# Ten weight buffers, loads six slots ahead, and the last two slots normalised by VectorE

## The chip, the core and the metric

The kernel runs on one core of a Trainium2 chip. The metric is the time of one execution on the device in microseconds; three executions before the change took 618.8, 619.45 and 624.15 us (median 619.45).

## What is computed

The reference is one transformer layer on x of shape (8, 512, 128), float32: differential causal attention with 16 heads, then a top-1 mixture of eight experts. Only the second half is touched by the change:

```
x = layernorm(x + attention(x))
route = softmax(x @ router_w + router_b); e = argmax(route)
a, g = split(x @ w1[e], 2)            # w1[e]: 128 x 1024
y = (silu(a) * g) @ w2[e] * max(route) # w2[e]: 512 x 128
out = layernorm(x + y)                # each token through one expert
```

## The kernel before, in words

**Attention (up to about 483 us).** Eight batches of 512 tokens pass through 32 phases. The probabilities of a phase are written by ScalarE into one large tile, work (128 partitions x 9216 floats). TensorE multiplies them with the values in ten pieces per phase (pv); the semaphore s_pv counts these pieces. After the last piece nothing reads work any more.

**Sorting.** GpSimd scatters every batch's normalised tokens by indirect DMA to the table x_sorted in memory, ordered by expert (sort, line 1219). The experts of the slots and their first rows are computed by VectorE on the chip, in three groups: slots 0 to 4 after batch 5, slots 5 and 6 after batch 6, slots 7 to 22 after the last batch (last_experts and last_rows, lines 1527 and 1547). FIRST = [0, 5, 7] holds the first slot of each group.

**The expert slots.** There are NSLOT = 23 slots. A slot has one expert and 256 rows (slots 0 to 15, WIDE = 2 blocks of 128) or 128 rows (slots 16 to 22, WIDE = 1). For slot j the steps are:

- SyncE: weights(j) (line 607) loads w1 and w2 of the slot's expert, 128 x 1536 floats (786 KB), to wbuf[j % 4] after down(j - 4) is done; then it loads the slot's rows from x_sorted into xs (part of the tile xr, line 639) after mix(j - 4) has read the buffer. Both are issued on SyncE's one queue, in program order. For slots 0, 5 and 7 the loads wait in addition for the group's experts (s_es), and the rows for their offsets (s_base) and for the scatters of the batches (s_scat).
- TensorE: turn_x(j) (line 856) transposes the rows; VectorE copies them to xst (take_x, line 1660). hidden(j) (line 867) is the up-projection: four blocks f, each a gate half and a value half. down(j) (line 884) is the down-projection.
- ScalarE: silu(j) (line 1054). VectorE: gate(j) multiplies (line 1692), mix(j) (line 1666) adds the residual and takes mean and variance.
- GpSimd: spread(j) (line 1276) makes the reciprocal root and the shift; ScalarE's normalise(j) (line 1044) writes ynorm[j % 2] once the scatters of slot j - 2 have landed; GpSimd's scatter(j) (line 1268) sends the rows to the output by indirect DMA, one per block.

**The order around the change.** Every engine runs its list in order. TensorE's order from slot 6 on is: hidden(6), turn_x(7), down(5), and then for each j from 7: hidden(j), turn_x(j + 1), down(j - 1). ScalarE does silu(j), then normalise(j - 2), then silu(j + 1). GpSimd does spread(j), then scatter(j - 1). SyncE does weights(j), then the rows of slot j; ahead of slot 4 it issues eight paddings of 390 KB (line 625). The first four slots' weights are loaded before the attention ends, and with no wait for a slot.

Of the kernel before, what the change touches and what calls it, by code (L numbers as in the profile page):

```python
# [18 lines left out]
P = 128  # L19
# [89 lines left out]
SORTED_ROWS = NX * REGION + PAD  # L109

RING = 4

XW = E + 2

# [98 lines left out]
def build(nc, xT, x, wq, wv, wo, lam, rms, router_w, router_b, w12, c_rope, c_sign, c_ident, c_mask, c_tri, c_iota,  # L213
          c_rows, c_pad, out):
    with ExitStack() as ctx:
        def sb(name, shape, dt=F32):
            return ctx.enter_context(nc.sbuf_tensor(name, shape, dt))
# [4 lines left out]
        def sem(name):  # L222
            return ctx.enter_context(nc.semaphore(name))
# [133 lines left out]
        xr_flat = xr[:, :, :].rearrange("p i t -> p (i t)")  # L357
        xs = xr_flat[:, 0:XS].rearrange("p (n a d) -> p n a d", n=RING, a=SLOT // P)
        xst = xr_flat[:, XS:XS + 2 * SLOT].rearrange("p (n t) -> p n t", n=2)
        sa = sb("sa", [P, NF, SLOT])  # L360
        u_s = sb("u_s", [P, 2, NF, SLOT])
        ymix, ynorm = (sb(name, [P, 2, SLOT // P, E]) for name in ("ymix", "ynorm"))
# [73 lines left out]
        s_wg = [sem(f"s_wg{i}") for i in range(RING)]  # L436
        s_xs = [sem(f"s_xs{i}") for i in range(RING)]
        s_xturn = sem("s_xturn")
        s_xst = sem("s_xst")
# [4 lines left out]
        s_ln = sem("s_ln")  # L444
        s_rs2 = sem("s_rs2")
        s_norm = sem("s_norm")
        s_outs = [sem("s_outs0"), sem("s_outs1")]

        block = ctx.enter_context(nc.Block())
# [4 lines left out]
        def wait(eng, s, n):  # L454
            if not isinstance(n, int) or n > 0:
                eng.wait_ge(s, n)
# [92 lines left out]
        def _(sp):  # L549
# [57 lines left out]
            def weights(j):  # L607

                if j in FIRST:
                    sp.wait_ge(s_es, FIRST.index(j) + 1)  # L610
                wait(sp, s_y, j - RING + 1)
                c = COLUMN[j]
                row = sp.value_load(es_i[0:1, c:c + 1], min_val=0, max_val=(NX - 1) * P)
                sp.dma_start(wbuf[:, j % RING, :], w12[bass.ds(row, P), :]).then_inc(s_wg[j % RING], 16)

            for j in range(RING):
                weights(j)
# [1 line left out]
            for j in range(NSLOT):  # L619
                if j == RING:  # L620
                    sp.wait_ge(s_pad, 1)
                    sp.wait_ge(s_spare, 16)
                    for e in range(NX):
                        row = sp.value_load(pad_i[0:1, e:e + 1], min_val=0, max_val=SORTED_ROWS - PAD)
                        sp.dma_start(x_sorted[bass.ds(row, PAD), :], c_pad).then_inc(s_padded, 16)
                if j >= RING:
                    weights(j)
# [18 lines left out]
        def _(pe):  # L646
# [220 lines left out]
            def hidden(j, between=None):  # L867
                k, n = j // RING, j % RING
                if j == 0:
                    wait(pe, s_nfree, NAT_OUT[-1])  # L870
                wait(pe, s_xst, j + 1)
                wait(pe, s_wg[n], 16 * (k + 1))
                for f in range(NF):

                    wait(pe, s_u, NF * (j - 1) + f + 1)
                    for h in range(2):
                        m = pe.matmul(banks[f][:, h * SLOT:h * SLOT + P * WIDE[j]],  # L877
                                      wbuf[:, n, h * FFN + f * P:h * FFN + (f + 1) * P], xst[:, n % 2, 0:P * WIDE[j]],
                                      start=h == 0, stop=True, skip_group_check=h == 1)
                    m.then_inc(s_h, 1)  # L880
                    if between and between[0] == f:
                        use(between[1], B - 1)

            def down(j):
                n = j % RING
                wait(pe, s_u, NF * (j + 1))

                if j >= 2:
                    wait(pe, s_ln, ln_before(j - 2) + 1 + WIDE[j - 2])
                for a in range(WIDE[j]):  # L890
                    for f in range(NF):
                        m = pe.matmul(banks[5 + n % 2][:, a * P:(a + 1) * P],  # L892
                                      u_s[:, n % 2, f, a * P:(a + 1) * P],
                                      wbuf[:, n, 2 * FFN + f * P:2 * FFN + (f + 1) * P],
                                      start=f == 0, stop=f == NF - 1)
                m.then_inc(s_y, 1)

# [36 lines left out]
        def _(act):  # L934
# [140 lines left out]
            for j in range(5, NSLOT):  # L1075
                silu(j)
                normalise(j - 2)
            for j in (NSLOT - 2, NSLOT - 1):
                normalise(j)


        @block.gpsimd
        def _(pool):
# [183 lines left out]

            def scatter(j):

                pool.wait_ge(s_norm, norm_before(j + 1))  # L1270
                for a in range(WIDE[j]):
                    nc.gpsimd.indirect_dma_start(out=out, out_offset=bass.IndirectOffsetOnAxis(row_u[:, j, a:a + 1], 0),  # L1272
                                                 in_=ynorm[:, j % 2, a, :], in_offset=None)\
                        .then_inc(s_outs[j % 2], 16)

            def spread(j):
                par, w = j % 2, WIDE[j]

                pool.wait_ge(s_ln, ln_before(j + 1))

                wait(pool, s_norm, norm_before(j - 1))
                nc.gpsimd.tensor_tensor(rstd2[:, par, 0:w], var2[:, par, 0:w], half[:, 0:w], ALU.pow).then_inc(s_rs2, 1)  # L1282
                pool.wait_ge(s_rs2, roots_before(j) + 1)
# [11 lines left out]
            spread(2)  # L1295
            spread(3)
            scatter(2)
            for j in range(4, NSLOT - 2):
                spread(j)
                scatter(j - 1)  # L1300
            scatter(NSLOT - 3)
            spread(NSLOT - 2)
            spread(NSLOT - 1)
            scatter(NSLOT - 2)
# [4 lines left out]
        def _(dve):  # L1309
# [356 lines left out]
            def mix(j):  # L1666
# [22 lines left out]
                wait(dve, s_ln, m + 1 + 3 * w)  # L1689
                V.tensor_scalar(var2[:, par, 0:w], bag2[:, par, 0:w, 1], LN_EPS, None, ALU.add).then_inc(s_ln, 1)  # L1690

            def gate(j, blocks=range(NF), turn_next=True):
                for f in blocks:
                    if f == NF - 1 and turn_next and j + 1 < NSLOT:
# [46 lines left out]
            for j in range(FIRST[2], NSLOT):  # L1741
                gate(j)
                mix(j - 1)
            mix(NSLOT - 1)


# [71 lines left out]
```

## Time and profile before

| what | value |
|---|---|
| profiled execution, its time | 619.12 us |
| its span | 617.3 us |
| TensorE busy with matmuls, whole span | 567.5 us (92%) |
| VectorE / ScalarE / GpSimd busy | 502.8 / 428.0 / 338.3 us |
| moved by DMA | 62.85 MB, mean 102 GB/s |
| weight loads of the slots | 23 of 768 KB each (786 KB in thousands) |

The span is the profiled stretch on the core; the execution's own time is 1.8 us longer. Busy shares are means over the whole kernel. The expert stage is the last 134 us; there DMA moves about 190 GB/s. A row of a timeline gives start, duration, engine, line of the kernel, operation, what is written from what, and in brackets the idle time before it with what ended it. In the rows, wbuf is the weights' tile, xr is the tile that holds the slots' rows, and "x4" merges four instructions in a row.

### The profile page before, as it was taken

How to read it: one execution, taken by the hardware profiler on the slowest of the kernel's cores; microseconds unless marked ns; L12 is line 12 of the kernel's file. 1: busy time of each engine (PE TensorE's matmuls, PEld its weight loads, DVE VectorE, ACT ScalarE, POOL GpSimd, SP SyncE). 2: the span in 40 equal slices, each digit the busy share in tenths (PEclk: the TensorE clock that was granted, in tenths of full speed). 3: DMA queues.
4: the chain of work that ended last, by engine and by line, in shares of the span. 5: the costliest groups of instructions: out<-in, count | busy, mean ns of one | idle time of the engine just before them, and what ended most of it. 6: DMA issues, size and time to landing. Idle time of an engine off the chain costs nothing.

```text
span 617.3 us, 30829 instructions
## 1 busy us (share of the span) xinstructions
PE 567.5 (92%) x12925; PEld 340.8 (55%) x12925; DVE 502.8 (81%) x1249; ACT 428.0 (69%) x900; POOL 338.3 (55%) x575
## 2 busy tenths in 40 slices
PE   5499999999999999999999999999999898999982
PEld 1245454455554554455455545545554687899972
DVE  4477898998998999899989989999965788766652
ACT  4004788998887898888789888888888434344431
POOL 5322033772677397557739773752745227555674
PEclk9555899999999999999999999999999899999997
DMA  4603313411432332134133313312106655556670
GB/s 111 180 7 109 97 35 91 107 48 37 113 89 59 89 99 61 50 89 114 41 93 88 87 49 87 100 40 61 34 10 236 192 183 161 191 184 192 196 245 19
DMA packets 44083, 62.85 MB, mean 102 GB/s; under 512 B 13436, under 2 KB 35196, under 8 KB 43800
## 3 DMA queue, kind: packets, MB, share of 16 engines
q1 hardware_dynamic: 38888, 54.31, 30.8%
q0 software_dynamic: 2416, 5.08, 2.3%
q8 instruction: 102, 1.67, 1.2%
q10 hardware_dynamic: 2640, 1.48, 0.9%
q14 instruction: 37, 0.30, 0.2%
HBM read 42.79 MB, written 21.65 MB: 104 GB/s over the span
## 4 chain that ended last, share of the span: by engine, by line
PE 48%; DVE 22%; POOL 15%; issue 6%; DMA 4%; ACT 2%; POOLq 0%; SPq 0%; DVEq 0%; ACTq 0%
DVE mr L1378 14%; PE bank L741 10%; PE bank L877 8%; PE bank L674 7%; PE bank L656 6%; PE bank L892 3%; POOL x_all L1216 3%; PE bank L752 3%; PE bank L758 2%; PE bank L794 1%; PE bank L784 1%; PE bank L693 1%; DMA xr<-x_sorted 1%; POOL dif L1162 1%; POOL rstd L1213 1%
## 5 line engine op out<-in xcount | busy, mean ns | idle before, releaser
L1378 DVE TENSOR_REDUCE mr<-bank 128x8 f32<-128x512 f32 x576 | 363.1, 681 | 45.2 <-PE bank L674 42.6
L948 ACT ACTIVATE work<-bank 128x512 f32<-128x512 f32 x576 | 313.3, 600 | 55.5 <-PE bank L693 49.4
L741 PE MATMUL bank<-work,v_aug 128*32 128x256 f32 (+6 forms) x2560 | 172.2, 369 | 0.0
L674 PE MATMUL bank<-kd,qd 24*64 24x192 bf16 (+7 forms) x2048 | 172.1, 296 | 0.0
L693 PE MATMUL bank<-qd,kd 27*64 27x320 bf16 (+7 forms) x2048 | 161.2, 286 | 0.0
L656 PEld LDWEIGHTS bank<-bits 32*64 32x64 bf16 x4608 | 79.5, 105 | 142.2 <-DVE mr L1378 66.1
L656 PE MATMUL bank<-bits 32*64 32x64 bf16 (+2 forms) x4608 | 135.1, 213 | 20.8 <-DMA kd<-qk_parts 10.9
L741 PEld LDWEIGHTS bank<-work,v_aug 128*32 128x32 f32 x2560 | 62.2, 109 | 57.6 <-issue 23.1
L877 PE MATMUL bank<-xr,wbuf 128*128 128x256 f32 (+1 forms) x368 | 74.1, 354 | 4.5 <-DVE xr L1664 4.2
L1128 POOL CAST msplit<-mt 128x32 bf16<-128x32 f32 x32 | 6.8, 211 | 119.2 <-DVE mt L1388 119.2
L674 PEld LDWEIGHTS bank<-kd,qd 24*64 24x64 bf16 x2048 | 69.3, 111 | 0.2 <-issue 0.2
L877 PEld LDWEIGHTS bank<-xr,wbuf 128*128 128x128 f32 x368 | 61.4, 194 | 12.0 <-DVE xr L1664 5.5
L693 PEld LDWEIGHTS bank<-qd,kd 27*64 27x64 bf16 x2048 | 65.6, 108 | 0.0
L1061 ACT ACTIVATE sa<-bank 128x256 f32<-128x256 f32 (+1 forms) x92 | 30.8, 350 | 46.9 <-PE bank L877 38.1
L1228 POOL DMA_INDIRECT x_sorted<-x_all,pos_u x32 | 31.8, 994 | 26.8 <-DVE pos_u L1468 19.0
L1272 POOL DMA_INDIRECT out_dram<-ynorm,row_u x39 | 39.5, 1012 | 10.3 <-issue 8.7
L1701 DVE TENSOR_TENSOR u_s<-sa,bank 128x256 f32<-128x256 f32 (+1 forms) x92 | 32.4, 375 | 11.3 <-ACT sa L1061 10.8
L1098 POOL TENSOR_TENSOR xr<-xt_s,rope 128x512 f32<-128x512 f32 x28 | 34.7, 1275 | 10.0 <-DMA xt_s<-in_xT 10.0
L892 PE MATMUL bank<-wbuf,u_s 128*128 128x128 f32 x312 | 38.5, 275 | 0.0
L892 PEld LDWEIGHTS bank<-wbuf,u_s 128*128 128x128 f32 x312 | 36.6, 192 | 0.1
L1050 ACT ACTIVATE ynorm<-ymix,shift,rstd 128x128 f32<-128x128 f32 x39 | 17.4, 485 | 21.6 <-POOL shift L1285 12.9
L1282 POOL TENSOR_TENSOR rstd<-var,half 128x2 f32<-128x2 f32 (+1 forms) x23 | 15.5, 673 | 26.8 <-DVE var L1690 26.6
(198 smaller groups left out, 639.4 us busy)
## 6 DMA issues: line engine op xcount, KB each, us to landing
wbuf<-in_w SPq DMA_DIRECT2D x23, 768.0 KB, 4.4
qk_parts<-parts SPq DMA_DIRECT2D x91, 128.0 KB, 2.7
kd<-qk_parts SPq DMA_DIRECT2D x64, 96.0 KB
qd<-qk_parts SPq DMA_DIRECT2D x62, 96.0 KB
x_sorted<-in_c_pad SPq DMA_DIRECT2D x9, 390.0 KB, 4.3
xr<-x_sorted SPq DMA_DIRECT2D x16, 130.0 KB, 3.6
xt_s<-in_xT SPq DMA_DIRECT2D x8, 256.0 KB
xn<-in_x SPq DMA_DIRECT2D x7, 256.0 KB
```

The lines of the kernel that those rows point to most:

```text
L656: pe.matmul(bk[L * c:L * c + L, :].rearrange("p (n t) -> p n t", t=L)[:, first:first + step * (wide - 1) + 1:step, cols], unit_h[lo:lo + L ...
L674: m = pe.matmul(bk[L * c:L * c + L, cols], qd[lo:lo + KROWS, s % 2, second, c, L * n:L * n + L], kd[lo:lo + KROWS, s % 2, second, c, 0:key ...
L693: m = pe.matmul(bk[L * c:L * c + L, cols], kd[lo:lo + KROWS + MAXROWS, s % 2, second, c, L * n:L * n + L], qd[lo:lo + KROWS + MAXROWS, s % ...
L741: m = pe.matmul(pv_b[32 * t:32 * t + 32, lo:hi], v_aug[:, vb, kv + v, kb, :], prob[:, pos, r, lo - back:hi - back], start=piece == 0, stop ...
L877: m = pe.matmul(banks[f][:, h * SLOT:h * SLOT + P * WIDE[j]], wbuf[:, n, h * FFN + f * P:h * FFN + (f + 1) * P], xst[:, n % 2, 0:P * WIDE[j]],
L892: m = pe.matmul(banks[5 + n % 2][:, a * P:(a + 1) * P], u_s[:, n % 2, f, a * P:(a + 1) * P], wbuf[:, n, 2 * FFN + f * P:2 * FFN + (f + 1) ...
L948: nc.scalar.activation(prob[:, pos, r, :], st_b[no % ST_RING][:, :], ACT.Exp, scale=HD ** -0.5).then_inc(s_sfree, 1)
L1098: nc.gpsimd.tensor_tensor(xr[:, i, :], xt_s[:, :], rope[:, i, :], ALU.mult).then_inc(s_xr, 1)
L1228: nc.gpsimd.indirect_dma_start(out=x_sorted, out_offset=bass.IndirectOffsetOnAxis(pos_u[:, n:n + 1], 0), in_=x1_all[:, n, :], in_offset=None)\
L1272: nc.gpsimd.indirect_dma_start(out=out, out_offset=bass.IndirectOffsetOnAxis(row_u[:, j, a:a + 1], 0), in_=ynorm[:, j % 2, a, :], in_offse ...
L1378: V.tensor_reduce(mr[:, s % 2, u % 2, i, i:i + NB], nat_b[no % NAT_RING][:, :].rearrange("p (n t) -> p n t", t=L), AX.X, ALU.max)\
L1701: V.tensor_tensor(u_s[:, j % 2, f, 0:cols], sa[:, f, 0:cols], banks[f][:, SLOT:SLOT + cols], ALU.mult)\
```

## The change

The weights get ten buffers: the four of wbuf, and six cut out of work (6 x 1536 = 9216 floats, all of it). Slot j uses buffer j % 10, and its load waits for down(j - 10). The first load into work (slot 4) waits for the last attention product. The loads of slots 4, 5 and 6 are issued together at SyncE's turn of slot 4, those of slots 7 to 13 together at the turn of slot 7, and then at the turn of slot j (8 to 16) that of slot j + 6; at the turns 17 to 22 there is none. In each turn the loads stand ahead of the slot's rows. For the last two slots GpSimd only takes the reciprocal root; VectorE subtracts the mean and multiplies in one instruction (last_rows_out), and the scatter waits for that.

```
--- before.py
+++ after.py
@@ -109,6 +109,8 @@
 SORTED_ROWS = NX * REGION + PAD
 
 RING = 4
+WRING = 10
+LAST = NSLOT - 2
 
 XW = E + 2
 
@@ -357,6 +359,8 @@
         xr_flat = xr[:, :, :].rearrange("p i t -> p (i t)")
         xs = xr_flat[:, 0:XS].rearrange("p (n a d) -> p n a d", n=RING, a=SLOT // P)
         xst = xr_flat[:, XS:XS + 2 * SLOT].rearrange("p (n t) -> p n t", n=2)
+        w_slots = [wbuf[:, n, :] for n in range(RING)] + \
+                  [work[:, 3 * FFN * n:3 * FFN * n + 3 * FFN] for n in range(WRING - RING)]
         sa = sb("sa", [P, NF, SLOT])
         u_s = sb("u_s", [P, 2, NF, SLOT])
         ymix, ynorm = (sb(name, [P, 2, SLOT // P, E]) for name in ("ymix", "ynorm"))
@@ -433,7 +437,7 @@
         s_spare = sem("s_spare")
         s_padded = sem("s_padded")
         s_scat = [sem(f"s_scat{i}") for i in range(3)]
-        s_wg = [sem(f"s_wg{i}") for i in range(RING)]
+        s_wg = [sem(f"s_wg{i}") for i in range(WRING)]
         s_xs = [sem(f"s_xs{i}") for i in range(RING)]
         s_xturn = sem("s_xturn")
         s_xst = sem("s_xst")
@@ -444,6 +448,7 @@
         s_ln = sem("s_ln")
         s_rs2 = sem("s_rs2")
         s_norm = sem("s_norm")
+        s_last = sem("s_last")
         s_outs = [sem("s_outs0"), sem("s_outs1")]
 
         block = ctx.enter_context(nc.Block())
@@ -608,10 +613,16 @@
 
                 if j in FIRST:
                     sp.wait_ge(s_es, FIRST.index(j) + 1)
-                wait(sp, s_y, j - RING + 1)
+                if j == RING:
+                    sp.wait_ge(s_pv, NPV * NS)
+                wait(sp, s_y, j - WRING + 1)
                 c = COLUMN[j]
                 row = sp.value_load(es_i[0:1, c:c + 1], min_val=0, max_val=(NX - 1) * P)
-                sp.dma_start(wbuf[:, j % RING, :], w12[bass.ds(row, P), :]).then_inc(s_wg[j % RING], 16)
+                sp.dma_start(w_slots[j % WRING], w12[bass.ds(row, P), :]).then_inc(s_wg[j % WRING], 16)
+
+            AHEAD = {RING: list(range(RING, FIRST[2])), FIRST[2]: list(range(FIRST[2], FIRST[2] + 7))}
+            for j in range(FIRST[2] + 1, NSLOT - 6):
+                AHEAD[j] = [j + 6]
 
             for j in range(RING):
                 weights(j)
@@ -623,8 +634,8 @@
                     for e in range(NX):
                         row = sp.value_load(pad_i[0:1, e:e + 1], min_val=0, max_val=SORTED_ROWS - PAD)
                         sp.dma_start(x_sorted[bass.ds(row, PAD), :], c_pad).then_inc(s_padded, 16)
-                if j >= RING:
-                    weights(j)
+                for k in AHEAD.get(j, []):
+                    weights(k)
                 if j in FIRST:
                     i = FIRST.index(j)
                     if i == 2:
@@ -869,13 +880,13 @@
                 if j == 0:
                     wait(pe, s_nfree, NAT_OUT[-1])
                 wait(pe, s_xst, j + 1)
-                wait(pe, s_wg[n], 16 * (k + 1))
+                wait(pe, s_wg[j % WRING], 16 * (j // WRING + 1))
                 for f in range(NF):
 
                     wait(pe, s_u, NF * (j - 1) + f + 1)
                     for h in range(2):
                         m = pe.matmul(banks[f][:, h * SLOT:h * SLOT + P * WIDE[j]],
-                                      wbuf[:, n, h * FFN + f * P:h * FFN + (f + 1) * P], xst[:, n % 2, 0:P * WIDE[j]],
+                                      w_slots[j % WRING][:, h * FFN + f * P:h * FFN + (f + 1) * P], xst[:, n % 2, 0:P * WIDE[j]],
                                       start=h == 0, stop=True, skip_group_check=h == 1)
                     m.then_inc(s_h, 1)
                     if between and between[0] == f:
@@ -891,7 +902,7 @@
                     for f in range(NF):
                         m = pe.matmul(banks[5 + n % 2][:, a * P:(a + 1) * P],
                                       u_s[:, n % 2, f, a * P:(a + 1) * P],
-                                      wbuf[:, n, 2 * FFN + f * P:2 * FFN + (f + 1) * P],
+                                      w_slots[j % WRING][:, 2 * FFN + f * P:2 * FFN + (f + 1) * P],
                                       start=f == 0, stop=f == NF - 1)
                 m.then_inc(s_y, 1)
 
@@ -1075,8 +1086,6 @@
             for j in range(5, NSLOT):
                 silu(j)
                 normalise(j - 2)
-            for j in (NSLOT - 2, NSLOT - 1):
-                normalise(j)
 
 
         @block.gpsimd
@@ -1267,7 +1276,10 @@
 
             def scatter(j):
 
-                pool.wait_ge(s_norm, norm_before(j + 1))
+                if j < LAST:
+                    pool.wait_ge(s_norm, norm_before(j + 1))
+                else:
+                    pool.wait_ge(s_last, j - LAST + 1)
                 for a in range(WIDE[j]):
                     nc.gpsimd.indirect_dma_start(out=out, out_offset=bass.IndirectOffsetOnAxis(row_u[:, j, a:a + 1], 0),
                                                  in_=ynorm[:, j % 2, a, :], in_offset=None)\
@@ -1280,6 +1292,8 @@
 
                 wait(pool, s_norm, norm_before(j - 1))
                 nc.gpsimd.tensor_tensor(rstd2[:, par, 0:w], var2[:, par, 0:w], half[:, 0:w], ALU.pow).then_inc(s_rs2, 1)
+                if j >= LAST:
+                    return
                 pool.wait_ge(s_rs2, roots_before(j) + 1)
                 for a in range(w):
                     nc.gpsimd.tensor_scalar(shift2[:, par, a:a + 1], bag2[:, par, a, 0:1], rstd2[:, par, a:a + 1],
@@ -1295,10 +1309,10 @@
             spread(2)
             spread(3)
             scatter(2)
-            for j in range(4, NSLOT - 2):
+            for j in range(4, LAST):
                 spread(j)
                 scatter(j - 1)
-            scatter(NSLOT - 3)
+            scatter(LAST - 1)
             spread(NSLOT - 2)
             spread(NSLOT - 1)
             scatter(NSLOT - 2)
@@ -1688,6 +1702,13 @@
                     V.bn_aggr(bag2[:, par, a, :], bst2[:, a, :]).then_inc(s_ln, 1)
                 wait(dve, s_ln, m + 1 + 3 * w)
                 V.tensor_scalar(var2[:, par, 0:w], bag2[:, par, 0:w, 1], LN_EPS, None, ALU.add).then_inc(s_ln, 1)
+
+            def last_rows_out(j):
+                par = j % 2
+                wait(dve, s_rs2, roots_before(LAST) + j - LAST + 1)
+                wait(dve, s_outs[par], outs_before(j, par))
+                V.tensor_scalar(ynorm[:, par, 0, :], ymix[:, par, 0, :], bag2[:, par, 0, 0:1], rstd2[:, par, 0:1],
+                                ALU.subtract, ALU.mult).then_inc(s_last, 1)
 
             def gate(j, blocks=range(NF), turn_next=True):
                 for f in blocks:
@@ -1742,6 +1763,8 @@
                 gate(j)
                 mix(j - 1)
             mix(NSLOT - 1)
+            last_rows_out(NSLOT - 2)
+            last_rows_out(NSLOT - 1)
 
 
 def kernel(L0_attn_x, L0_attn_Wq, L0_attn_Wk, L0_attn_Wv, L0_attn_Wo, L0_attn_lambda_q1, L0_attn_lambda_k1,
```

## Rows read from the trace of the kernel before

**Rows 1.** Groups of instructions, 525 to 578 us: xcount, busy us, mean ns, idle us before
```profile
L877 PE MATMUL bank<-xr,wbuf 128*128 128x256 f32 x160 | 36.3, 380 | 0.1
```

**Rows 2.** TensorE's timeline, slot 5's up-projection and slot 7's transpose: start us, us, what [idle before]
```profile
519.32 3.72 PE L877 MATMUL bank<-xr,wbuf 128*128 128x256 f32 x16 [2.54 <-DVE xr L1664]
528.74 0.38 PE L864 MATMUL bank<-ident,xr 128*128 128x128 f32 x2
```

**Rows 3.** SyncE's timeline, its DMA issues, same columns
```profile
468.04 3.72 SPq L614 DMA_DIRECT2D wbuf<-in_w  x4
496.46 0.37 SPq L614 DMA_DIRECT2D wbuf<-in_w  x1
504.68 0.39 SPq L639 DMA_DIRECT2D xr<-x_sorted  x1
518.68 0.35 SPq L614 DMA_DIRECT2D wbuf<-in_w  x1
524.86 0.38 SPq L639 DMA_DIRECT2D xr<-x_sorted  x1
526.01 0.35 SPq L614 DMA_DIRECT2D wbuf<-in_w  x1
```

**Rows 4.** The page's DMA issues: count, KB each, median us to landing
```profile
wbuf<-in_w SPq DMA_DIRECT2D x23, 768.0 KB, 4.4
xr<-x_sorted SPq DMA_DIRECT2D x16, 130.0 KB, 3.6
```

**Rows 5.** DMA issues in windows from 467, 468.5, 469.6, 480 and 524 us
```profile
wbuf<-in_w SPq DMA_DIRECT2D x1, 768.0 KB, 4.2
wbuf<-in_w SPq DMA_DIRECT2D x1, 768.0 KB, 6.4
wbuf<-in_w SPq DMA_DIRECT2D x1, 768.0 KB, 7.7
x_sorted<-x_all,pos_u POOLq DMA_INDIRECT x1, 3.1
xr<-x_sorted SPq DMA_DIRECT2D x1, 130.0 KB, 2.3
```

**Rows 6.** Windows: us, busy time of each engine, granted TensorE clock, DMA share, GB/s
```profile
469.00:479.00 10.00, 9.14 (x202) 5.59 (x206) 4.15 (x22) 8.75 (x19) 5.12 (x6) 1.00 0.93 340
475.00:478.00 3.00, 3.00 (x86) 1.70 (x82) 1.75 (x10) 2.97 (x8) 0.00 (x0) 1.00 1.02 411
484.00:487.00 3.00, 3.00 (x7) 2.46 (x8) 2.67 (x6) 1.96 (x3) 0.00 (x0) 0.50 0.87 239
516.80:519.30 2.50, 0.00 (x0) 0.00 (x0) 2.36 (x10) 0.00 (x0) 1.89 (x3) 1.00 0.22 71
```

**Rows 7.** TensorE's timeline, the first up-projection
```profile
483.97 5.27 PE L877 MATMUL bank<-xr,wbuf 128*128 128x256 f32 x16
```

**Rows 8.** TensorE's timeline, slots 17, 18 and 22
```profile
583.46 1.95 PE L877 MATMUL bank<-xr,wbuf 128*128 128x128 f32 x16
586.51 1.95 PE L877 MATMUL bank<-xr,wbuf 128*128 128x128 f32 x16
600.58 0.33 PE L864 MATMUL bank<-ident,xr 128*128 128x128 f32 x1 [0.86 <-DMA xr<-x_sorted]
601.65 1.95 PE L877 MATMUL bank<-xr,wbuf 128*128 128x128 f32 x16
```

**Rows 9.** Waits of ScalarE, 584 to 600 us: us in total, times, longest
```profile
ACT ynorm L1050 <- DMA out_dram<-ynorm,row_u: 7.6, 3, 3.3
```

**Rows 10.** The chain that ended last, two DMAs: start us, us, what
```profile
584.67 4.28 DMA out_dram<-ynorm,row_u
596.50 4.04 DMA xr<-x_sorted
```

**Rows 11.** Last slots (timeline of all engines), and the instructions of line 1657
```profile
610.00 0.96 POOL L1272 DMA_INDIRECT out_dram<-ynorm,row_u  x1 [0.30 <-issue]
L1657 DVE TENSOR_SCALAR x_all<-res,bag,rstd x4: 340/342/346, 501.5 to 502.3; 128x128 f32<-128x128 f32 x4
```

More of the change, by code:

```diff
@@ L111 @@
 RING = 4
+WRING = 10
+LAST = NSLOT - 2
 XW = E + 2
@@ L359, in build @@
         xst = xr_flat[:, XS:XS + 2 * SLOT].rearrange("p (n t) -> p n t", n=2)
+        w_slots = [wbuf[:, n, :] for n in range(RING)] + \
+                  [work[:, 3 * FFN * n:3 * FFN * n + 3 * FFN] for n in range(WRING - RING)]
         sa = sb("sa", [P, NF, SLOT])
@@ L435, in build @@
         s_scat = [sem(f"s_scat{i}") for i in range(3)]
-        s_wg = [sem(f"s_wg{i}") for i in range(RING)]
+        s_wg = [sem(f"s_wg{i}") for i in range(WRING)]
         s_xs = [sem(f"s_xs{i}") for i in range(RING)]
@@ L446, in build @@
         s_norm = sem("s_norm")
+        s_last = sem("s_last")
         s_outs = [sem("s_outs0"), sem("s_outs1")]
@@ L610, in weights @@
                     sp.wait_ge(s_es, FIRST.index(j) + 1)
-                wait(sp, s_y, j - RING + 1)
+                if j == RING:
+                    sp.wait_ge(s_pv, NPV * NS)
+                wait(sp, s_y, j - WRING + 1)
                 c = COLUMN[j]
                 row = sp.value_load(es_i[0:1, c:c + 1], min_val=0, max_val=(NX - 1) * P)
-                sp.dma_start(wbuf[:, j % RING, :], w12[bass.ds(row, P), :]).then_inc(s_wg[j % RING], 16)
+                sp.dma_start(w_slots[j % WRING], w12[bass.ds(row, P), :]).then_inc(s_wg[j % WRING], 16)
+            AHEAD = {RING: list(range(RING, FIRST[2])), FIRST[2]: list(range(FIRST[2], FIRST[2] + 7))}
+            for j in range(FIRST[2] + 1, NSLOT - 6):
+                AHEAD[j] = [j + 6]
             for j in range(RING):
@@ L625, in _ @@
                         sp.dma_start(x_sorted[bass.ds(row, PAD), :], c_pad).then_inc(s_padded, 16)
-                if j >= RING:
-                    weights(j)
+                for k in AHEAD.get(j, []):
+                    weights(k)
                 if j in FIRST:
@@ L871, in hidden @@
                 wait(pe, s_xst, j + 1)
-                wait(pe, s_wg[n], 16 * (k + 1))
+                wait(pe, s_wg[j % WRING], 16 * (j // WRING + 1))
                 for f in range(NF):
@@ L877, in hidden @@
                         m = pe.matmul(banks[f][:, h * SLOT:h * SLOT + P * WIDE[j]],
[L878 removed]
+                                      w_slots[j % WRING][:, h * FFN + f * P:h * FFN + (f + 1) * P], xst[:, n % 2, 0:P * WIDE[j]],
                                       start=h == 0, stop=True, skip_group_check=h == 1)
@@ L893, in down @@
                                       u_s[:, n % 2, f, a * P:(a + 1) * P],
-                                      wbuf[:, n, 2 * FFN + f * P:2 * FFN + (f + 1) * P],
+                                      w_slots[j % WRING][:, 2 * FFN + f * P:2 * FFN + (f + 1) * P],
                                       start=f == 0, stop=f == NF - 1)
@@ L1077, in _ @@
                 normalise(j - 2)
-            for j in (NSLOT - 2, NSLOT - 1):
-                normalise(j)
         @block.gpsimd
@@ L1268, in scatter @@
             def scatter(j):
-                pool.wait_ge(s_norm, norm_before(j + 1))
+                if j < LAST:
+                    pool.wait_ge(s_norm, norm_before(j + 1))
+                else:
+                    pool.wait_ge(s_last, j - LAST + 1)
                 for a in range(WIDE[j]):
@@ L1282, in spread @@
                 nc.gpsimd.tensor_tensor(rstd2[:, par, 0:w], var2[:, par, 0:w], half[:, 0:w], ALU.pow).then_inc(s_rs2, 1)
+                if j >= LAST:
+                    return
                 pool.wait_ge(s_rs2, roots_before(j) + 1)
@@ L1297, in _ @@
             scatter(2)
-            for j in range(4, NSLOT - 2):
+            for j in range(4, LAST):
                 spread(j)
                 scatter(j - 1)
-            scatter(NSLOT - 3)
+            scatter(LAST - 1)
             spread(NSLOT - 2)
@@ L1690, in mix, with last_rows_out @@
                 V.tensor_scalar(var2[:, par, 0:w], bag2[:, par, 0:w, 1], LN_EPS, None, ALU.add).then_inc(s_ln, 1)
+            def last_rows_out(j):
+                par = j % 2
+                wait(dve, s_rs2, roots_before(LAST) + j - LAST + 1)
+                wait(dve, s_outs[par], outs_before(j, par))
+                V.tensor_scalar(ynorm[:, par, 0, :], ymix[:, par, 0, :], bag2[:, par, 0, 0:1], rstd2[:, par, 0:1],
+                                ALU.subtract, ALU.mult).then_inc(s_last, 1)
             def gate(j, blocks=range(NF), turn_next=True):
@@ L1744, in _ @@
             mix(NSLOT - 1)
+            last_rows_out(NSLOT - 2)
+            last_rows_out(NSLOT - 1)
 def kernel(L0_attn_x, L0_attn_Wq, L0_attn_Wk, L0_attn_Wv, L0_attn_Wo, L0_attn_lambda_q1, L0_attn_lambda_k1,
```

## The prediction

> **What bounds the kernel now.** I first read the page for the split of the span, then the expert stage alone (469 to 617 us), since the change touches nothing earlier. The groups of instructions between 525 and 578 us show TensorE with 160 up-projection matmuls and 0.1 us of idle time before them [rows 1]: from slot 6 to slot 15 TensorE sets the pace, and a weight load that lands earlier can give nothing there. TensorE's own timeline around slot 7 then says when each input is needed: the up-projection of slot 5 starts at 519.32, and the transpose of slot 7's rows at 528.74 without a wait [rows 2]. SyncE's timeline says when inputs are asked for: slot 7's weights at 518.68, slot 7's rows at 524.86 [rows 3]. The rows landed 2.3 us after the issue, at 527.2 [rows 5], so they were 1.5 us ahead of their need. That slack is what the argument turns on.
>
> In the one-block slots at the end the picture differs. Slots 17 and 18 start 3.05 us apart (583.46, 586.51), which is the pace without waits; from slot 18 to slot 22 TensorE takes 15.14 us (586.51 to 601.65) where four slots at that pace take 12.2 [rows 8]. The missing 2.9 us are what the earlier loads can win.
>
> **Part 1, slots 4 to 6.** Their loads now go out in one go from 496.46; before, 5 and 6 went later. Four issues took 3.72 us of SyncE, 1.12 us each from start to start [rows 3], so SyncE is free at about 499.8, long before it asks for slot 4's rows at 504.68, which wait for slot 0's rows to be mixed. The added wait for the last attention products is over by then too (SyncE has just issued eight paddings). TensorE has no wait for rows in this stretch. Cost and gain: nothing; the cover is the 4.9 us until 504.68.
>
> **Part 2, the seven loads at slot 7.** In SyncE's order the loads of slots 7 to 13 now stand ahead of slot 7's rows. The first goes out at 518.68 as before (it waits for the last group's experts), and the waits of the others, at most for slot 3's down-projection, are past. SyncE therefore reaches the rows at 518.68 + 7 x 1.12 = 526.5 instead of 524.86. That alone is 1.6 us.
>
> The larger cost is in the transfers. Seven loads of 786 KB are 5.5 MB on the queue on which the rows follow. Four loads issued together at 468.04 show what such a queue does [rows 3, 5]: they landed 4.2, 6.4 and 7.7 us after their issues, about 472.2, 475.6 and 478.0. The first was no later than one alone (4.4 [rows 4]), though three more were behind it. So they were served one after the other, not in shares, and what stands behind a burst waits for its end. The steady stage agrees: a load asked for at 526.01 and landing 4.4 later is followed by rows asked for at about 527.1 and landing 3.6 later, 0.3 after it [rows 3, 4].
>
> The stretch of that burst ran at 340 GB/s with its scatters [rows 6], 2.31 us per load; four scatters ran beside it, and about five fall on the new burst, so I take this row. The last load lands at 518.68 + 4.4 + 6 x 2.31 = 537.0, the rows 0.3 later, at 537.3. TensorE's transpose wants them at 528.74 and is followed in its order by slot 5's down-projection and everything else: it stands 8.6 us. Behind it nothing else runs out of order, so the whole is paid. Bounds: at 411 GB/s, the best three microseconds of that burst [rows 6], a load takes 1.91 us and the stall is 6.2; at the 2.9 us between the first three landings it is 12.
>
> The Trainium skill, page DMA: Bandwidth & Descriptors, section Queues, rings and completion order, says that on each DMA engine descriptors are consumed in ring order, and also that completion isn't in order per issuing engine. The staggered landings agree with the first half; of the second no row here shows anything.
>
> **Part 3, the clock after the stall.** After 2 us without matmuls at 481 the granted clock was 0.50 from 484 to 487, which is the 1.2 GHz level; it did not fall around the 2.5 us pause at 516.8 [rows 6]. The up-projection that ran into it took 5.27 us [rows 7] against 3.72 [rows 2]. An 8.6 us pause is longer than both, so I add the difference, 1.6 us, rounded to 1.7 for the transpose. Bounds: nothing, and 3.2 if the low level lasts twice as long.
>
> **Part 4, slots 8 to 16.** Each load of slot j+6 waits for the same down-projection (slot j-4) as slot j's load did before, and slot j's rows still stand behind one load. Same order, same bytes, same pace: nothing, but for a shift by the stall. Slot 8's rows stand behind one more load (about 539.6) and are needed only after slot 5's down-projection and slot 7's up-projection, past 542.
>
> **Part 5, slots 17 to 22.** No load is left. First, ScalarE waited for result scatters three times, 7.6 us [rows 9], with the next SiLU behind it; one scatter asked for at 584.67 landed after 4.28 us beside a weight load [rows 10], where one in quiet took 3.1 [rows 5]. GpSimd's own order, which sets when the scatters go out, is not changed. The three waits lie in series behind fixed issue times, so they give 1.0 once, not three times (none to 1.3). Second, TensorE stood 0.86 us for slot 22's rows [rows 8], which took 4.04 us behind a load [rows 10]; at 2.3, and asked for earlier, they are no longer late: 0.9 (none to 1.0). Next late is VectorE's gate, then GpSimd.
>
> **Part 6, the last two slots.** GpSimd drops two shifts of 0.27 with the gaps around them, and ScalarE's two 0.48 us normalisations are replaced by two of VectorE; the same shape of tensor_scalar took 0.34 [rows 11]. VectorE has nothing left but these once slot 22 is mixed. The last scatter starts at 610.00 [rows 11]. With GpSimd's pow ending 0.3 earlier and the shorter step to the scatter I take 0.55; it can't be more than the two shifts and one 0.48 (1.0), and a handover by another semaphore could eat it (none).
>
> **The sum.** Profiled execution 619.12 us (span 617.3): + 8.6 + 1.7 - 1.0 - 0.9 - 0.55 = 626.97, say 627. The median of the runs shown, 619.45, is 0.3 above this execution, which I don't add.
>
> **Rivals.**
> A, the rows are not held (not slower). If rows don't queue behind the loads, they are asked for at 526.5 and land after 2.3 to 4.04 us [rows 5, 10], at 528.8 to 530.5: a stall of 0.1 to 1.8, short enough to keep the clock. Total 619.12 + 1.0 - 2.45 = 617.7 (616.8 to 618.5). It decides against me if the rows land before about 530. For it: no row shows rows behind more than one load. Against: the first of four loads was not slowed by the others. Chance 0.17.
>
> B, the burst is fast and the stall cheap. At 1.91 us per load the stall is 6.2; with 1.0 for the clock and 3.0 won at the end the total is 623.3 (622 to 625). For it: the best rows of the old burst; against: the scatters that fall on it too. Chance 0.15. The same page of the Trainium skill (section Anatomy of one DMA) fits a DMA as 2.0 us plus bytes over 436e3; by that, as an estimate, seven loads end 14.6 us after 518.68, and the total would be near 621.5.
>
> C, the burst is slower than the old one: 2.9 us per load, stall 12, and a clock that stays low longer: 630 to 634. Chance 0.08.
>
> That the loads are not six slots ahead in effect is half true: from slot 8 on each is issued at the same event as before. This is in part 4 and carries no chance of its own.
>
> **Numbers.** My forecast has 0.60, its own range is 624.5 to 629.5. A measurement of this kernel can tell about 1% (6.2 us) from no change. Slower by over 1% (above 625.6): nine tenths of the forecast plus C, 0.61. Faster by over 1% (below 613.3): every part that wins, together 3.3, does not reach it: 0.02. The rest, 0.37, is A, B and the forecast's lower edge. The range 617.5 to 631 leaves out about half of A (0.09) and the upper part of C (0.05).
>
> **What would show it.** In the changed profile: seven weight loads from about 518.7 to 525.8 on SyncE; slot 7's rows asked for near 526.5 and landing near 537; a wait of TensorE's transpose of 8 to 9 us on that transfer, and a granted clock near 0.5 after it; 0.1 us of idle after that up to slot 15; no wait for rows after 578 plus the shift; ScalarE's waits for scatters down to some 4 us; the up-projections of slots 18 to 22 about 1.9 us closer. If the rows land by 530, step 2 is wrong and A holds; if the wait is there and the clock stays at 1, part 3 is wrong alone.

## The result, and the profile after

The changed kernel takes 627.87 us (median of 10 executions, 626.12 to 635.0), the kernel before 619.92 beside it. The ratio of the undisturbed executions is 1.0133, with a 95% interval of 1.0089 to 1.0176: slower, by 1.3%. The execution profiled took 626.69 us (span 624.8), against 619.12 (617.3) before.

SyncE's timeline of the changed kernel, its issues around slot 7's turn (start us, us, line, what):

```profile
518.84 2.71 SPq L621 DMA_DIRECT2D work<-in_w  x3
522.32 3.67 SPq L621 DMA_DIRECT2D wbuf<-in_w  x4
526.89 0.39 SPq L650 DMA_DIRECT2D xr<-x_sorted  x1
```

The burst begins where the single load of slot 7 began before [rows 3], and the rows of slot 7 are asked for 8.05 us later, not 6.2. TensorE's timeline of the changed kernel from slot 6's up-projection on:

```profile
525.33 3.72 PE L888 MATMUL bank<-xr,work 128*128 128x256 f32 x16
537.55 0.69 PE L875 MATMUL bank<-ident,xr 128*128 128x128 f32 x2 [8.49 <-DMA xr<-x_sorted]
538.03 3.62 PE L903 MATMUL bank<-work,u_s 128*128 128x128 f32 x16
541.44 3.86 PE L888 MATMUL bank<-xr,work 128*128 128x256 f32 x16
545.35 1.95 PE L903 MATMUL bank<-work,u_s 128*128 128x128 f32 x16
```

Slot 6's up-projection is followed by 8.49 us of nothing, ended by the DMA of slot 7's rows; before, the same transpose ran at 528.74 without a wait [rows 2]. The next two rows show the second cost: slot 5's down-projection takes 3.62 us, where the next one, at full clock, takes 1.95 (last row). The DMA issues of the changed kernel, the first three loads of the burst and slot 7's rows, each with its us from issue to landing:

```profile
work<-in_w SPq DMA_DIRECT2D x1, 768.0 KB, 5.3
work<-in_w SPq DMA_DIRECT2D x1, 768.0 KB, 7.2
work<-in_w SPq DMA_DIRECT2D x1, 768.0 KB, 8.2
xr<-x_sorted SPq DMA_DIRECT2D x1, 130.0 KB, 10.6
```

The first three loads land 5.3, 7.2 and 8.2 us after issues that are some 1.2 us apart, at about 524.1, 527.2 and 529.4, so each lands later than the one in front, and the rows land 10.6 us after theirs, at 537.5. One lone set of rows took 2.3 [rows 5]. The windows of the changed kernel (us; busy time of TensorE, its weight loads, VectorE, ScalarE, GpSimd; then granted clock, DMA share, GB/s):

```profile
528.00:530.00 2.00, 1.05 (x5) 0.57 (x4) 1.05 (x3) 0.77 (x2) 1.64 (x4) 1.00 1.06 431
532.00:534.00 2.00, 0.00 (x0) 0.00 (x0) 0.00 (x0) 0.00 (x0) 0.00 (x0) 0.50 1.02 421
536.00:538.00 2.00, 0.45 (x2) 0.46 (x3) 0.00 (x0) 0.00 (x0) 0.00 (x0) 0.50 0.89 346
540.00:542.00 2.00, 2.00 (x10) 1.91 (x10) 0.32 (x2) 0.00 (x0) 0.00 (x0) 0.52 0.00 0
542.00:544.00 2.00, 2.00 (x11) 1.77 (x10) 1.76 (x10) 0.77 (x2) 0.48 (x1) 1.00 0.31 46
```

Two things are to be seen. All DMA engines are full at 400 to 430 GB/s almost until the rows land (346 in the window in which they do), so the burst is moved at the rate of the transfers and not of their issue. And the clock is granted at 0.50 (1.2 GHz) from about 531.7 until 541.9, through most of the stall and some 4 us of work behind it.

At the end the kernel is faster. TensorE's timeline of the changed kernel, the up-projections of slots 18 and 22; then, from its chain of waits, one result scatter (start us, us from issue to landing):

```profile
597.21 2.05 PE L888 MATMUL bank<-xr,work 128*128 128x128 f32 x16
609.74 1.95 PE L888 MATMUL bank<-xr,wbuf 128*128 128x128 f32 x16
...
602.93 2.21 DMA out_dram<-ynorm,row_u
```

Slot 18 to slot 22 takes 12.53 us where it took 15.14 [rows 8]. The scatter is down from 4.28 us [rows 10] to 2.21. And ScalarE's waits for scatters from 1 us ahead of slot 18's up-projection to the end (total us, times, longest), in the kernel before and in the changed one; [rows 9] covers only a part of these slots:

```profile
ACT ynorm L1050 <- DMA out_dram<-ynorm,row_u: 8.7, 4, 3.3
ACT ynorm L1061 <- DMA out_dram<-ynorm,row_u: 7.4, 5, 2.3
```

So the waits for scatters are still there, and the sum is only 1.3 us less; but the longest is down from 3.3 to 2.3 us, and that one had held TensorE up. What stands between slot 18's and slot 19's up-projection, three rows before and two after:

```profile
589.03 0.88 ACT L1050 ACTIVATE ynorm<-ymix,shift,rstd 128x128 f32<-128x128 f32 x2 [3.31 <-DMA out_dram<-ynorm,row_u]
589.18 0.33 PE L864 MATMUL bank<-ident,xr 128*128 128x128 f32 x1 [0.72 <-DMA xr<-x_sorted]
591.04 2.05 PE L877 MATMUL bank<-xr,wbuf 128*128 128x128 f32 x16 [0.64 <-DVE xr L1664]
598.14 0.88 ACT L1061 ACTIVATE ynorm<-ymix,shift,rstd 128x128 f32<-128x128 f32 x2 [1.48 <-DMA out_dram<-ynorm,row_u]
600.15 2.05 PE L888 MATMUL bank<-xr,work 128*128 128x128 f32 x16
```

From slot 18's to slot 19's up-projection it was 4.53 us (586.51 to 591.04) and is 2.94 (597.21 to 600.15). Before, ScalarE's SiLU stood behind the late normalisation, VectorE behind the SiLU, and the up-projection behind VectorE's copy of the rows; TensorE's transpose had also waited 0.72 us for slot 19's rows. No run separates the scatter's share from the rows'. The last two slots, from the timeline of all engines of the changed kernel:

```profile
615.36 0.36 DVE L1710 TENSOR_SCALAR ynorm<-ymix,bag,rstd 128x128 f32<-128x128 f32 x1
616.08 0.35 DVE L1710 TENSOR_SCALAR ynorm<-ymix,bag,rstd 128x128 f32<-128x128 f32 x1 [0.37 <-POOL rstd L1294]
616.17 1.03 POOL L1284 DMA_INDIRECT out_dram<-ynorm,row_u  x1 [0.17 <-issue]
617.51 0.96 POOL L1284 DMA_INDIRECT out_dram<-ynorm,row_u  x1 [0.30 <-issue]
```

VectorE's two normalisations take 0.36 and 0.35 us, and the second waits 0.37 us for GpSimd's root.

Between marks that both timelines have, the 7.5 us of span lie so:

| stretch | before | after | difference |
|---|---|---|---|
| start to slot 7's first load | 518.68 | 518.84 | +0.16 |
| first load to slot 7's transpose | 10.06 | 18.71 | +8.65 |
| to slot 8's up-projection | 7.46 | 9.59 | +2.13 |
| to slot 18's up-projection | 50.31 | 50.07 | -0.24 |
| to slot 22's up-projection | 15.14 | 12.53 | -2.61 |
| to the last scatter's start | 8.35 | 7.77 | -0.58 |
| to the end of the span | 7.30 | 7.29 | 0 |

### The profile page after: what moved, and what is told of

Same layout as the page of the kernel before. It is cut to its first block, busy times and chain, and to the rows that moved or that the text cites. A ratio compares the mean times of both kernels' runs of the same rounds, so it can differ in the third digit from the quotient of the medians.

```text
span 624.8 us, 30825 instructions
## 1 busy us (share of the span) xinstructions
PE 568.9 (91%) x12925; PEld 342.7 (55%) x12925; DVE 503.8 (81%) x1251; ACT 426.8 (68%) x898; POOL 337.8 (54%) x573
## 4 chain that ended last, share of the span: by engine, by line
PE 47%; DVE 21%; POOL 15%; issue 6%; DMA 6%; ACT 2%; SPq 1%; POOLq 0%; DVEq 0%; ACTq 0%
DVE mr L1392 14%; PE bank L752 10%; PE bank L888 8%; PE bank L685 7%; PE bank L667 6%; PE bank L903 4%; POOL x_all L1225 3%; PE bank L763 3%; PE bank L769 2%; DMA xr<-x_sorted 2%; PE bank L805 1%; PE bank L795 1%; PE bank L704 1%; ACT work L959 1%; POOL dif L1171 1%
## 5 line engine op out<-in xcount | busy, mean ns | idle before, releaser
L667 PE MATMUL bank<-bits 32*64 32x64 bf16 (+2 forms) x4608 | 135.2, 213 | 21.2 <-DMA kd<-qk_parts 10.6
L888 PE MATMUL bank<-xr,work 128*128 128x256 f32 (+1 forms) x192 | 37.4, 348 | 2.7 <-DVE xr L1678 2.5
L888 PE MATMUL bank<-xr,wbuf 128*128 128x256 f32 (+1 forms) x176 | 37.0, 363 | 1.2 <-DVE xr L1678 1.1
L888 PEld LDWEIGHTS bank<-xr,work 128*128 128x128 f32 x192 | 31.4, 192 | 6.1 <-DVE xr L1678 3.0
L888 PEld LDWEIGHTS bank<-xr,wbuf 128*128 128x128 f32 x176 | 30.2, 197 | 5.3 <-DVE xr L1678 1.7
```

Source lines behind the costliest of these rows:

```text
L667: pe.matmul(bk[L * c:L * c + L, :].rearrange("p (n t) -> p n t", t=L)[:, first:first + step * (wide - 1) + 1:step, cols], unit_h[lo:lo + L ...
```

## The experiments

The theory: slot 7's rows stand behind six more loads on SyncE's queue, and the clock falls in the stall. Rivals: the engines are simply full and hold every transfer, on whatever queue; or something else about the new buffers holds slot 7 up; or the clock costs nothing of its own.

**Two loads a turn, no burst (e1_spread, e11_spread_again).**

```
-AHEAD = {4: [4, 5, 6], 7: [7, 8, 9, 10, 11, 12, 13]}; then AHEAD[j] = [j + 6]
+AHEAD = {4: [4, 5, 6], 7: [7], 8: [8, 9], 9: [10, 11], 10: [12, 13], 11: [14, 15],
+         12: [16, 17], 13: [18, 19], 14: [20], 15: [21], 16: [22]}
```

> The changed kernel, but at slot 7's turn only slot 7's weights are asked for; slots 8 to 22 follow two a turn (8 and 9 at turn 8, ...) until they are six ahead, then one a turn. Theory (the rows of slot 7 stand in SyncE's queue behind six more loads): rows asked for near 524.9 and landed near 527.2, no wait of TensorE's transpose, granted clock stays at 1.0 there, the gains of the end stay (2.9 for the short slots, 0.6 for the last two): 8.7 + 2.1 less than the changed kernel, about 616 us, 0.5% below the kernel before. Rival (it is the new buffers in the dead probabilities, or the amount of data in flight, that holds slot 7 up): a wait of several us stays near slot 7 or comes back at slots 8 to 13, total 620 or more.

> The kernel with two loads a turn once more, for the size of its gain: by the theory 3.5 us less than the kernel before from slot 6 on (2.9 in the short slots, 0.6 in the last two), so 0.5 to 0.6%; the rival is that the first comparison's 0.6% was scatter between executions and there is no difference.

The first comparison gave 617.89 us against 618.83, ratio 0.9939 (0.9896 to 0.9982); the second 616.67 against 619.08, 0.9953 (0.993 to 0.9976). Both are faster than the kernel before, by half a per cent. SyncE's and TensorE's timelines of the second:

```profile
518.82 0.35 SPq L621 DMA_DIRECT2D work<-in_w  x1
525.00 0.38 SPq L651 DMA_DIRECT2D xr<-x_sorted  x1
526.15 1.46 SPq L621 DMA_DIRECT2D work<-in_w  x2
519.46 5.41 PE L889 MATMUL bank<-xr,work 128*128 128x256 f32 x16 [2.53 <-DVE xr L1679]
```

The rows of slot 7 are asked for 6.2 us after the first load, as before, and TensorE's transposes of slots 7 and 8 run without a wait:

```profile
526.70 3.62 PE L889 MATMUL bank<-xr,work 128*128 128x256 f32 x16
530.16 0.38 PE L876 MATMUL bank<-ident,xr 128*128 128x128 f32 x2
532.16 3.62 PE L889 MATMUL bank<-xr,work 128*128 128x256 f32 x16
535.62 0.38 PE L876 MATMUL bank<-ident,xr 128*128 128x128 f32 x2
```

So the loss comes with the burst, and neither with the new buffers nor with loading six slots ahead. The first comparison stayed 2 us above the 616 expected, and the second is within 1. One thing in the way is in the timeline above: slot 5's up-projection took 5.41 us instead of 3.72, with the low clock, after a pause of 2.5 us that the kernel before has as well (with 3.72 behind it, [rows 2]). More on that at the end.

**Four loads instead of seven (e3_burst4).**

```
-AHEAD[7] = [7, ..., 13]; then AHEAD[j] = [j + 6]
+AHEAD[7] = [7, 8, 9, 10]; then AHEAD[j] = [j + 3]
```

> The changed kernel with four loads at slot 7's turn (7 to 10) and then three slots ahead. Theory: the rows wait for the last load in front; each load is 2.1 to 2.3 us, so three loads fewer bring the rows from 537.5 to 530.5 to 531.3, wait of TensorE 1.8 to 2.6 instead of 8.5, clock stays at 1.0 or falls only briefly; at the end loads still go out until slot 19, so about half of the 2.9 is won: total near the kernel before, 618.5 to 620.5. Rival (the wait is no matter of how many loads stand in front): wait unchanged at 8 us, total 626.

TensorE's timeline, slot 7's transpose and the down-projection after it:

```profile
530.53 0.64 PE L875 MATMUL bank<-ident,xr 128*128 128x128 f32 x2 [2.61 <-DMA xr<-x_sorted]
530.96 3.42 PE L903 MATMUL bank<-work,u_s 128*128 128x128 f32 x16
```

The first load went out at 517.70, so TensorE's transpose ran 12.8 us after it, against 18.7 with seven: 5.9 us for three loads, 1.96 each. The wait was 2.6 us, the upper end of what was expected, and the clock fell here too, after a pause of only 2.6 us (3.42 for the down-projection). Total 619.83 us, ratio 1.0003 (0.996 to 1.0046). One expectation missed: the short slots took 12.74 us (589.74 to 602.48), nearly the whole gain, though loads still went out until slot 19's turn. In this execution the gain at the end is not in proportion to the loads that are left out.

**The same burst, the rows ahead of six of its loads (e7_rows_first).**

```
 turn 7: weights(7)
-        weights(8) ... weights(13); rows(7)
+        rows(7); weights(8) ... weights(13)
```

> The changed kernel with the same seven loads at slot 7's turn, but slot 7's rows asked for behind the first of them and ahead of the other six. Theory (position in SyncE's queue decides): slot 7's rows land 2 to 3 us after their issue and TensorE doesn't wait at slot 7; slot 8's rows now stand behind seven loads, land 16 us or more after the first of the six, and the same stall of 7 to 9 us stands one slot later; execution within 1 us of the changed kernel (626 to 628). Rival (full engines hold everything, wherever it stands): slot 7's rows land late too, 6 us or more after their issue.

The DMA issue of slot 7's rows (us to landing), and TensorE's timeline at slot 8's transpose:

```profile
xr<-x_sorted SPq DMA_DIRECT2D x1, 130.0 KB, 2.4
544.02 0.69 PE L878 MATMUL bank<-ident,xr 128*128 128x128 f32 x2 [8.88 <-DMA xr<-x_sorted]
```

The rows that stand ahead of the burst land in 2.4 us, though six loads are asked for right behind them. The stall, 8.88 us, stands one slot later, where the next rows are behind the same loads. The one execution took 627.21 us. The position on the queue decides which slot pays.

**The rows on ScalarE's queue (e2_rows_act).**

```
-SyncE:   wait for offsets and scatters; rows(7) behind weights(7..13)
+ScalarE: the same waits and rows(7), behind normalise(3)
+SyncE:   goes on to slot 8; waits for offsets and scatters ahead of rows(8)
```

> The changed kernel with slot 7's rows alone asked for by ScalarE on its own queue (after its work for slots 5 and 3), near 526.3; the burst of seven loads stays on SyncE's queue, and slot 8's rows too. Theory (held by order in the queue): slot 7's rows land within 2.5 to 5 us although the engines are full, TensorE waits for them 0 to 2.5 us instead of 8.5; slot 8's rows still stand behind eight loads, land near 539.7, and are needed near 535, so a wait of 3 to 5 us appears there; total about 4 to 5 us under the changed kernel, 622. Rival (held by the full DMA engines, whatever the queue): slot 7's rows still land at 533 or later, wait over 5 us at slot 7.

ScalarE's issue and its landing, TensorE's wait, and two windows:

```profile
527.41 0.41 ACTq L1097 DMA_DIRECT2D xr<-x_sorted  x1
xr<-x_sorted ACTq DMA_DIRECT2D x1, 130.0 KB, 8.8
536.24 0.69 PE L879 MATMUL bank<-ident,xr 128*128 128x128 f32 x2 [4.72 <-DMA xr<-x_sorted]
528.00:530.00 2.00, 2.00 (x11) 1.77 (x10) 1.73 (x9) 0.56 (x2) 0.06 (x1) 1.00 1.02 423
534.00:536.00 2.00, 0.00 (x0) 0.00 (x0) 0.00 (x0) 0.00 (x0) 0.00 (x0) 0.87 1.05 430
```

This expectation fell. On a queue of its own the 130 KB took 8.8 us, not 2.5 to 5. Counted from the first load (520.01) TensorE got them after 16.2 us instead of 18.7: the private queue saved 2.5 of the 8.5. The wait itself is 4.72 us, but 1.3 of the difference to 8.49 is TensorE coming later, largely since slot 5's up-projection took 5.41 us here. Slot 8's rows then didn't stall, since their wait had been paid at slot 7, and the execution took 626.23 us; from the first load to slot 18's up-projection it was 76.74 us (520.01 to 596.75) where the changed kernel had 78.37. So the rival is right by the larger part: with the engines full (share 1.02 to 1.05) a set of small rows came late on this queue too. GpSimd's scatters at the start of the burst say nothing clear on a third queue: the last of them took 5.7 us here, but 5.2 in the kernel before, beside one load. What helped is to stand ahead of the burst or to have none.

**Matmuls in the stall (e6_keep_warm, e12_keep_warm_again).**

```
 hidden(6)
+for _ in range(32):
+    pe.matmul(unused bank, ident, ident)      # nothing reads it
 turn_x(7)
```

> The changed kernel with 32 transposes-worth of matmuls of the identity into an unused bank (about 7 us) between slot 6's up-projection and slot 7's transpose, where TensorE stands for 8.5 us anyway. Theory (2.1 us of the loss is the lower clock after the stall): granted clock stays at 1.0, the down-projection after the stall takes 1.95 and not 3.6, total 2 us under the changed kernel. Rival (the clock costs nothing beyond what other waits hide): same total.

> The changed kernel with 32 identity matmuls in TensorE's stall at slot 7, once more, since the first execution profiled lost its gain to a late scatter near the end. Theory (the low clock after the stall costs 2.1): slot 7's up-projection starts 20.7 us after the first load of the burst was issued, where the changed kernel has 22.6; total 2 us, 0.3%, under the changed kernel. Rival: equal totals.

> The changed kernel once more, beside the two below on the same chip. Both theories: 1.3% slower than the kernel before, 627 to 628.

TensorE's timeline of the second (x64: each of the 32 float32 matmuls stands there twice), with the window in which the added work ends:

```profile
529.27 7.31 PE L936 MATMUL bank<-ident 128*128 128x128 f32 x64
538.54 3.62 PE L888 MATMUL bank<-xr,work 128*128 128x256 f32 x16
536.00:538.00 2.00, 2.00 (x20) 1.92 (x19) 0.42 (x1) 0.00 (x0) 0.00 (x0) 1.00 0.42 149
```

The clock stays at 1.00 and slot 7's up-projection starts 20.61 us after the first load (517.93), against 22.65 in the changed kernel beside it (519.83 to 542.48): 2.04 us, of which 0.2 is that the rows came sooner. The first execution with added matmuls gave 20.7, against 22.6 in the first of the changed kernel. The cleaner measure leaves the rows out and takes in all of the low clock: from slot 7's transpose to slot 8's up-projection it is 7.53 and 7.52 us with the added matmuls, 10.00 and 9.59 in the changed kernel, 7.46 in the kernel before. So the low clock costs 2.1 to 2.5 us there, and the matmuls give them back.

Not all of it reaches the end. From slot 18's to slot 22's up-projection the two profiled executions with added matmuls took 13.26 and 15.14 us, where the five others with the seven-load burst took 12.51 to 12.54. In the slower one ScalarE waited 3.7 us for one result scatter, though no loads were left:

```profile
600.07 0.49 ACT L1064 ACTIVATE ynorm<-ymix,shift,rstd 128x128 f32<-128x128 f32 x1 [3.72 <-DMA out_dram<-ynorm,row_u]
```

Why these scatters landed later is open; no run separates chance from an effect of the added work. In the totals the gain isn't resolved: ratio 1.0135 (1.0105 to 1.0165) beside 1.0153 (1.0106 to 1.02) for the changed kernel on the same chip, and 1.0098 (1.0057 to 1.014) the first time.

**Each half of the end alone (e4_last_only, e5_loads_only).** One is the kernel before with VectorE's normalisation of the last two slots, the other the changed kernel without it.

> The kernel before with the last two slots normalised by VectorE and nothing else. Theory: from the start of slot 22's up-projection to the start of the last scatter 7.8 us, where the kernel before has 8.35 and the changed one 7.77; total about 0.6 us less, 618.5. Rival (those 0.6 us of the changed kernel come from the missing loads at the end): 8.3 us.

> The changed kernel with the last two slots normalised by ScalarE as before. Theory: the same stall of 8.5 us at slot 7's transpose and the same short slots (slot 18 to slot 22 in 12.5 us), and 8.35 us from slot 22's up-projection to the last scatter: 627.3. Rival: 7.8 us there.

TensorE's and GpSimd's timelines of the first (slot 22's up-projection, the last scatter):

```profile
599.38 1.95 PE L879 MATMUL bank<-xr,wbuf 128*128 128x128 f32 x16
607.16 0.96 POOL L1275 DMA_INDIRECT out_dram<-ynorm,row_u  x1 [0.30 <-issue]
```

That is 7.78 us; in the other it was 609.08 to 617.43, 8.35 us, with a stall of 8.46 at slot 7 and 12.54 us from slot 18 to 22. So the 0.58 us are VectorE's. The 2.6 are the loads': the first has 14.92 us from slot 18 to 22 (584.46 to 599.38), nearly the 15.14 of before. The executions took 616.27 and 626.6 us; they are single ones, and the first load of slot 7 alone starts up to 2.2 us earlier or later in them than in the kernel before, so the totals are not used.

**GpSimd's order (e8_spread_scatter_first, e9_wide_scatter_first).** Both start from the kernel with two loads a turn.

```
 for j in range(4, LAST):
+    scatter(j - 1)          # e8: always; e9: for j < 15 only
     spread(j)
-    scatter(j - 1)
```

> The kernel with two loads a turn (no burst), and in GpSimd's order slot j - 1's scatter ahead of slot j's reciprocal root from slot 4 to slot 20. Theory (what is left at the end is ScalarE waiting for scatters that GpSimd sends late): ScalarE's waits for scatters, 8.7 us after 575 us, fall below 3, the four short slots take 12.2 instead of 12.5, the last two scatters go out about 0.5 to 1 earlier: 615 to 616.5, 0.1 to 0.2% under the kernel with two loads a turn. Rival (GpSimd now stands waiting for ScalarE's normalisation, and the root behind it is late): no gain or up to 2 us slower.

> The kernel with two loads a turn, and the scatter ahead of the next slot's root on GpSimd only at slots 4 to 14, where TensorE sets the pace; from slot 15 the old order. Theory: the scatters of slots 3 to 13 go out about 4 us earlier, ScalarE's first wait for a scatter near slot 17 goes, the others stay behind GpSimd's own queue, four short slots in 12.2 to 12.5 us, no measurable change of the total (within 0.1% of the kernel with two loads a turn). Rival: the late root makes VectorE's mixing late even in the wide slots, total over 1 us more.

ScalarE's waits after 575 us in the first:

```profile
ACT ynorm L1062 <- POOL shift L1300: 13.4, 7, 3.0
```

The waits for scatters are gone and longer ones for GpSimd's shift stand in their place: slots 18 to 22 took 13.75 us and the total was 619.18, ratio 1.0004 (0.9974 to 1.0035). The rival held: GpSimd now stands waiting for ScalarE's normalisation, 9.9 us in all, and its root and shift come late. With the other order in the wide slots only:

```profile
ACT ynorm L1062 <- DMA out_dram<-ynorm,row_u: 6.5, 5, 2.3
ACT ynorm L1062 <- POOL shift L1300: 2.3, 2, 1.2
```

With two loads a turn alone they were 7.4 and 1.4 us, the same in sum. The short slots took 12.34 us (586.36 to 598.70), against 12.52, and the total was 615.26 us (614.18 to 615.66), ratio 0.9933 (0.9908 to 0.9958). This is the fastest kernel run. Against two loads a turn alone (0.9953) the intervals overlap, so that the new order adds something isn't shown.

## Why the prediction was right, point by point

- **Slots 4 to 6 (nothing).** Right: TensorE had no wait for rows there, and the first load of slot 7's burst went out 0.16 us from where it was.
- **The rows asked for late.** 526.5 forecast, 526.89 measured; an issue of SyncE's took 1.15 us, not 1.12.
- **The burst.** Landing 537.3 forecast, 537.5 measured; stall 8.6 forecast, 8.49 measured as a wait and 8.65 between marks. The mechanism is shown by the runs with no burst, with a shorter one and with the rows ahead of it. The single prices were less exact than the sum, and that the sum came out within 0.2 us is in part luck: the first load took 5.3 us and not 4.4 (the same load with none behind it took 4.7 to 5.0); with four loads the rows came 12.8 us after the first where the same formula gives 11.6, and a further load cost 1.96, not 2.31. The errors cancel at seven. The bound of 411 GB/s was nearer for the further loads (1.91); the stall worked out with it is 6.1, not 6.2.
- **The clock.** 1.7 forecast, 2.13 between marks, 2.1 to 2.5 by the matmuls put in the stall. The term was at least a fifth too small: the down-projection behind the transpose ran wholly at the low level, and I had taken the price from an up-projection during which the clock came back.
- **Slots 8 to 16 (nothing).** Right: between slot 8's and slot 18's up-projection 0.24 us less.
- **Short slots.** The forecast 1.9 was too small; it measured 2.61 from slot 18 to 22. Slot 22's rows gave 1.08 (slot 21 to 22 in 2.90 us where it was 3.98), 0.9 forecast. The step that failed is the scatter's: 1.0 forecast, at most 1.3, and 1.59 measured from slot 18 to 19, in which slot 19's rows, 0.72 us late before, have a part that I overlooked. I took 3.1 for a scatter in quiet, from one to the sorted table, and the result scatter took 2.2. The pace without waits was misread as well: I took 3.05 us a slot, from slots 17 and 18, and slot 21 to 22 now takes 2.90, so more than 2.9 us could be won. The forecast that ScalarE's waits for scatters come down to some 4 us was wrong: from slot 18 on 8.7 became 7.4. With GpSimd's order turned round they are gone (e8), so that order keeps them. They cost TensorE little: its two waits left there are 0.20 and 0.39 us.
- **Last two slots.** 0.55 forecast, 0.58 measured, and in the kernel with that part alone 0.57.
- **The sum.** 626.97 forecast for a profiled execution, 626.69 measured; the too small gain (by 0.7) and the too small clock term (by 0.4) nearly cancel, which is luck.
- **Rival A**, rows not held, had the wrong price as well as the wrong outcome: even off the queue they land after 8.8 us and not after 2.3 to 4.04. "In order behind the burst" was thus only part of the cause; the other is that the engines have no room.
- **Rivals B and C.** The wait of 8.49 us lies between their 6.2 and 12, and the total outside the ranges of both.

## What to carry to other kernels

Loads issued further ahead cost nothing only if what is needed next doesn't stand behind them: before a prefetch depth is raised, add up the bytes that lie in front of the next small, urgent transfer (here 12.8 us until TensorE had the rows behind four loads of 786 KB, and 1.96 us for each further one), and compare with its slack (1.5 us here). The deeper ring filled at two loads a turn cost TensorE no wait; with the half microsecond of the last two slots this turned a loss of 1.3% into a gain of 0.5%. Moving the urgent transfer to ScalarE's queue saved 2.5 us of the 8.5 while the engines were full; moving it ahead saved that slot, and only having no burst saved the next one too.

## What the runs showed of the hardware

A 130 KB transfer of 520-byte rows on ScalarE's queue took 8.8 us beside SyncE's burst of 768 KB loads with 6 KB rows, where the same rows alone took 2.3 and, ahead of the burst on SyncE's queue, 2.4; I had expected at most 5.

The granted clock after one and the same pause isn't the same in every execution. TensorE pauses 2.5 us ahead of slot 5's up-projection in 13 of the 14 executions profiled (2.15 in the other). In 5 of them (both with the rows of slot 7 moved, both with two loads a turn and nothing else, one with the added matmuls) the clock fell to 0.50 and that up-projection took 5.41 us; in the other 9, the kernel before and the changed one among them, it took 3.72. The same window in the kernel before and in the second with two loads a turn:

```profile
521.00:523.00 2.00, 2.00 (x12) 1.72 (x11) 1.76 (x10) 1.69 (x5) 1.45 (x4) 1.00 0.87 361
521.00:523.00 2.00, 2.00 (x7) 1.54 (x6) 1.79 (x10) 1.42 (x4) 1.56 (x4) 0.50 0.81 336
```

That is 1.7 us, more than several of the effects looked for here, and it is one reason to compare stretches between marks rather than single totals.
